# Soft-rope attention: transposed scores moved right behind the maxima, and ScalarE's exponentials ahead of its bank copies

**Profile.** One profiled execution on the slowest core, in us unless ns is written; L12 is line 12 of the kernel. 1 busy time (PEld: TensorE's weight loads), 2 busy tenths in 40 slices (PEclk: granted clock), 3 DMA queues, 4 the chain that ended last, 5 costly groups with the idle time before them and its releaser, 6 DMA issues. The chain is left out here.

```text
span 1269.9 us, 33188 instructions
## 1 busy us (share of the span) xinstructions
PE 1161.6 (91%) x13643; PEld 600.8 (47%) x13643; DVE 913.7 (72%) x1503; ACT 678.3 (53%) x1076; POOL 553.4 (44%) x637
## 2 busy tenths in 40 slices
PE   5467999999999998998999999999999999999987
PEld 3223333333333333335556555655565556555554
DVE  7999797979786666756677667767766686677535
ACT  4325757666665554644455445544554565555443
POOL 2055446363635310456544554454446435544400
PEclk8677999999999999999899999999999999999999
DMA  2532436262524343005101220122022112202210
GB/s 64 122 98 40 100 61 131 41 138 47 118 58 92 92 122 94 18 1 133 49 26 32 56 55 18 40 56 56 13 52 64 40 34 56 56 12 54 56 27 17
DMA packets 60913, 77.51 MB, mean 61 GB/s; under 512 B 9010, under 2 KB 46684, under 8 KB 59740
## 3 DMA queue, kind: packets, MB, share of 16 engines
q1 hardware_dynamic: 59932, 74.61, 24.6%
q10 hardware_dynamic: 832, 0.79, 0.4%
HBM read 40.28 MB, written 19.92 MB: 47 GB/s over the span
## 5 line engine op out<-in xcount | busy, mean ns | idle before, releaser
L1899 POOL TENSOR_TENSOR b_W<-b_W,b_rot 128x512 f32<-128x512 f32 x128 | 160.6, 1274 | 261.4 <-DVE b_rot L1798 261.4
L603 DVE TENSOR_REDUCE a_mN<-ps 128x2 f32<-128x256 f32 (+3 forms) x256 | 202.5, 817 | 52.6 <-PE ps L399 52.2
L761 ACT ACTIVATE a_E<-ps 128x768 f32<-128x768 f32 (+1 forms) x192 | 168.8, 879 | 133.2 <-PE ps L425 130.4
L439 PE MATMUL ps<-a_E,a_v 128*36 128x512 f32 (+3 forms) x1024 | 178.0, 447 | 15.6 <-DVE a_Ot L623 8.7
L1260 PE MATMUL ps<-b_w_qkv,b_hT 128*128 128x512 f32 x384 | 184.7, 612 | 1.1 <-DVE b_v L1735 0.8
L1797 DVE TENSOR_TENSOR b_W<-ps,b_tab 128x512 f32<-128x512 f32 x128 | 87.9, 687 | 111.4 <-ACT b_sq L1556 111.2
L1546 ACT ACTIVATE b_E<-ps 128x512 f32<-128x512 f32 x128 | 69.4, 594 | 153.7 <-PE ps L1227 153.6
L1853 POOL TENSOR_TENSOR b_W<-b_W,b_rn 128x512 f32<-128x512 f32 x128 | 129.9, 1042 | 1.9
L393 PE MATMUL ps<-a_k,a_q 48*64 48x128 bf16 (+3 forms) x1024 | 78.9, 308 | 25.4 <-DMA a_k<-split_rows 15.9
L1260 PEld LDWEIGHTS ps<-b_w_qkv,b_hT 128*128 128x128 f32 x384 | 66.8, 189 | 73.2 <-issue 72.7
L439 PEld LDWEIGHTS ps<-a_E,a_v 128*36 128x36 f32 x1024 | 45.6, 112 | 113.5 <-issue 63.8
(11 more groups left out here) (250 smaller groups left out, 2354.7 us busy)
## 6 DMA issues: line engine op xcount, KB each, us to landing
a_Pq<-kept_probs SPq DMA_DIRECT2D x128, 72.0 KB
b_v_even<-b_v SPq DMA_DIRECT2D x16, 520.0 KB, 5.2
b_v_even<-b_v SPq DMA_DIRECT2D x16, 390.0 KB, 6.4
split_rows<-a_s SPq DMA_DIRECT2D x16, 384.0 KB, 2.8
a_q<-split_rows SPq DMA_DIRECT2D x32, 192.0 KB, 4.6
a_k<-split_rows SPq DMA_DIRECT2D x28, 192.0 KB, 5.4
split_rows<-a_s SPq DMA_DIRECT2D x16, 256.0 KB, 2.1
b_xT<-xs SPq DMA_DIRECT2D x16, 256.0 KB, 3.0
```

What stands on the lines that cost most here:

```text
L439: last = pe.matmul(ps[64 * e:64 * e + NODES * AUG, PV, P * j:SEQ], v2[:, j, at:at + NODES * AUG], E[g % 2][:, e, E_OFF[j]:E_OFF[j] + E_COL ...
L603: dve.tensor_reduce(mN[G_ % 2][:, i, 2 * pp:2 * pp + 2], ps[:, first:first + 2, off:off + P * i + P], AX_X, ALU.max).then_inc(S["max_sb"], 1)
L761: act.activation(E[g % 2][:, :, CHUNK_OFF[c]:CHUNK_OFF[c] + n], ps[:, S0:S0 + 2, 0:n], ACT.Exp, scale=SCALE_A).then_inc(S["E_sb"], 1)
L1899: pool.tensor_tensor(w, w, r, ALU.add).then_inc(S["add_sb"], 1)
```

**Old kernel.**

| | before |
|---|---|
| median time | 1271.48 us |
| profiled execution, its own time | 1271.69 us |
| its span | 1269.9 us |
| TensorE matmul busy | 1161.6 us (91%) |
| VectorE busy | 913.7 us (72%) |
| ScalarE busy | 678.3 us (53%) |
| GpSimd busy | 553.4 us (44%) |
| transposed scores, matmuls (L419) | 77.2 us |
| exponentials (L761) | 168.8 us |
| sums over values (L439) | 178.0 us |

**Computes.**

```python
q_r = q * cos_w + rotate_half(q) * sin_w
k_r = k * cos_w + rotate_half(k) * sin_w
node_w = jnp.einsum('bhik,bhjk->bhij', node_probs, node_probs)
scores = jnp.einsum('bhid,bhjd->bhij', q_r, k_r) * SCALE
scores = scores + jnp.log(node_w + 1e-08)
scores = jnp.where(causal[None, None], scores, -jnp.inf)
attn = jax.nn.softmax(scores, axis=-1)
out = jnp.einsum('bhij,bhjd->bhid', attn, v)
```

**Modification.** Within a part TensorE now does all chunks of transposed scores straight behind the maxima, ahead of turning the maxima, of the spare bank's products and of the sums. Where a part has two chunks (part 1 of step 3 of each 8), both now stand together. ScalarE does the exponentials ahead of its copies out of the spare bank. Nothing is added or removed.

```diff
@@ tensor
             if g is not None:
                 maxima(g, part)
             now = scores_at(r, part)
-            for s, c in now[:-1]:
+            for s, c in now:
                 scores(s, c)
             G_ = group_turned(r, part)
             if G_ is not None:
                 turn_maxima(G_)
             through_bank(r, part)
             if v is not None:
                 weighted(v, part)
-            for s, c in now[-1:]:
-                scores(s, c)
             yield
@@ scalar
         for r, part in places():
-            from_bank(r, part)
             for s, c in scores_at(r, part):
                 weights(s, c)
+            from_bank(r, part)
```

**Forecast.** TensorE was taken as the bound, with short waits. Waits for the maxima added 16 x 2.6 - 8 x 0.64 = 36 us; less a few tenths per group and a covered last group, +28 us: 1299 us, range 1284 to 1310.

**Effect.** Change in run time: +3.0%.

The changed kernel takes 1309.81 us (median of 4, 1309.18 to 1310.91) against 1271.81 us for the kernel before in the same comparison: a ratio of 1.0299, 95% interval 1.0286 to 1.0312, or 38.0 us more.

A forecast was written before the change was run, and what follows sets the result against it.

The forecast's parts named there:

- the scores merely change places with the next part's maxima: TensorE's cycle: parts follow without a gap, so scores moved ahead amount to a swap with the next part's maxima.
- The waits for exponentials: TensorE between chunks of scores: same work in between, so waits stay nearly at 8.9 us in 360 us.
- The part with two adjacent chunks: Where two chunks stand together: the second waits longer, the first, with sums ahead of it, less; no size given.
- the path from the copy of the maxima to its readers: Turned maxima to the scores reading them: 4.44 us from the copy's start; the distance to these scores shrinks.
- the groups which didn't wait: Groups with a longer bank product ahead of the reading scores: no wait before, about 2.6 us each after.
- 2.6 us for each of 16 groups: TensorE's wait for the maxima, against 0.64 us for half the groups before: 16 x 2.6 - 8 x 0.64 = 36 us.
- a path of 5.7 us: From the start of part 1's scores until the maxima are there: 1.27 us behind an exponential plus 4.44 us.
- 3.1 us of work beside it: TensorE's estimated work in that time: turning, two sets of sums, two of maxima, one of scores.
- other waits give back about 8 us: Other TensorE waits, absorbed by the new pauses: a few tenths per group back, from 36 to 28 us.
- The rescue: Maxima's rows land early enough, exponentials save most waits: about 1265 us; faster by over 0.2% had chance 0.07.

**Why the time rose, and where the forecast was right and wrong.**

**The main cause.** TensorE now reaches the scores that read the turned maxima before the DMAs have landed them, waits 23.5 us for them instead of 5.1, and runs part of the work behind these waits at half clock. The maxima of four pairs are turned, copied and sent by four DMAs, and the first transposed scores that read them come two parts later. The change puts a chunk of scores ahead of the turning and takes bank products and sums out from under the DMAs. With that dependency cut (DMAs to DRAM, no subtraction of maxima) the old order takes 1267.9 us and the new one 1275.1 us; with it, 1271.8 and 1309.8. So 38.0 - 7.2 = 30.8 of the 38.0 us hang on it. From the traces 18.4 us of that are the waits themselves, 23.5 us against 5.1. Another 8 to 11 us I estimate as the clock. There are seven stretches at 1.2 GHz between 140 and 580 us where before there was none, six of them right behind a wait for the maxima. A group of four pairs that holds one took 32.9 us, one of the same work that doesn't 31.3 us; seven times 1.6 us makes 11. Compared group by group, from one copy of maxima to the next, with the new order freed of the maxima, they come to 8 us: groups without a lowered stretch are 0.2 to 0.4 us longer than their wait explains, the six groups with one (one of them holds two) 1.3 to 2.3 us.

**Right: what bounds and what doesn't change.** The forecast said that TensorE is the bound, that no work is removed, and that in the cycle the scores merely change places with the next part's maxima. Busy times agree: VectorE 913.7 and 915.4 us, ScalarE 678.3 and 678.6. The waits for exponentials were to stay nearly as they are; from 180 to 540 us they went from 8.9 to 10.5 us. The part with two adjacent chunks was to lose in one wait what it gained in the other; it went from 1.07 to 1.13 us.

**Right: the distance that shrinks, and who pays.** It named the path from the copy of the maxima to its readers, and that the groups which didn't wait would now wait. They do: 14 waits of 1.4 to 2.0 us, against 8 waits of 0.54 to 0.83.

**Wrong: the size of the wait.** The forecast took 2.6 us for each of 16 groups, from a path of 5.7 us and 3.1 us of work beside it. Measured in one group: from the start of the scores done ahead of the turning (343.18) to the reading scores (348.52) it was 5.34 us, of which 3.67 passed before the wait began. The copy started 1.14 instead of 1.27 us in, 0.11 us of the difference because it began that much before the end that the trace gives for the exponential ahead of it; from copy to reader it took 4.20 instead of 4.44 us. The 3.67 us hold 3.4 us of work, estimated at 3.1, and a wait of 0.28 us for VectorE's split of the maxima ahead of their turning. That made the wait 1.67 us, and the growth over all groups 18.4 us instead of 36, also because 14 groups waited and not 16.

**Wrong: what follows a wait.** The forecast let other waits give back about 8 us. They gave nothing back, and the pauses absorbed next to nothing: freed of the maxima, the new order still costs 7.2 us, in waits for exponentials (15.1 to 19.3 us), for VectorE's maxima (8.9 to 12.2) and for GpSimd's values (6.8 to 8.9), while those for the products with the queries shrink (8.7 to 6.4). With the maxima waited for, the first three are the same to a tenth and the last is 5.3 us. Why the new order has these waits was not tested. And the clock wasn't thought of at all. The forecast of 28 us more was only 10 short of the 38 measured because three errors partly cancelled: a wait taken 18 us too long, 15 us of other waits with the wrong sign, and 8 to 11 us of clock left out. That the measured 1309.8 us lies within the forecast range, which ended at 1310, is luck to that extent. Waits, clock and the rest of the order sum to 18.4 + 11 + 7.2 = 36.6 us with the larger estimate of the clock and 33.6 with the smaller; 1.4 to 4.4 us are unassigned.

**Right about the other side.** The rescue that the forecast named and gave a small chance, exponentials that save most of their waits because no copy stands ahead of them, didn't come: up to 620 us these waits became fewer, 14 instead of 26, and longer, 19.3 us in all instead of 14.8.

**A check from the other side.** In the changed kernel with the maxima sent on two queues, they arrive about 0.8 us sooner. The waits fell by 11.7 us and the time by 19.8, to 1290.0 us; the granted clock went back to 1.00 from 140 to 540 us, and one lowered stretch instead of seven is left up to 580 us. The surplus of 8.1 us over the waits is of the size of the clock's share: six stretches fewer at 1.1 to 1.6 us are 7 to 10 us. TensorE's busy time fell by 9.1 us. Busy time is no pure measure of the clock, though: with the old order put back only in the part that turns the maxima and in the part that first reads them, it was 8.2 us above the kernel before with the clock at 1.00 from 140 to 540 us.

**Open.** Six of the 14 waits for the maxima were followed by the lower clock, and their length alone doesn't say which: 1.69 us, ended at 285.87, was followed by a full clock, 1.67 us at 348.52 and 1.69 us at 412.70 by the half one, and 2.03 us at 441.95 by a full one again. Which pauses tip it was not tested.

**What to carry to other kernels.**

In a cyclic order, moving a step ahead is the same as moving others behind it: list every producer and consumer pair in the cycle and count the work left between them, above all where a DMA lies between. A new pause on TensorE is to be priced with the work after it, which may run at the lower clock, and not only by its own length. An experiment that mixes two orders has seams of its own; here, cutting the disputed dependency in both orders gave a clean difference where applying the order to some parts did not.

**What the runs showed of the hardware.**

- With 14 pauses of 1.4 to 2.0 us for a DMA, one about every 30 us on an otherwise busy TensorE, the granted clock dropped to 0.50 seven times between 140 and 580 us, six times right behind such a pause. In the kernel before, and in the new order with the scores freed of the maxima, where those pauses are missing, there was no drop in that stretch. The total of busy time doesn't explain it: with the old order put back in the turning and the first reading part, TensorE was busy for 351.4 of the 400 us from 140 to 540 us, with no single wait above 1.3 us, and the clock stayed at 1.00; after the change it was busy for 351.6 us, with six drops. A drop made the 128x512 sums take 1.93 us instead of 1.05. The Trainium skill, "TensorE: Matmul & The Clock Gate", section "HAM oscillation — how this bites in real kernels", describes waits for DMA between bursts of matmuls after which the array starts again at the lower clock every time. The trace agrees in part: six of the 14 waits for the maxima were followed by the lower clock, the other eight by the full one.
- Four DMAs of 4 KB issued in a row take 2.44 us to issue; two on each of two engines 1.21 and 1.37 us. The maxima reached their readers 3.39 instead of 4.20 us after the copy began.
